# Causal linear attention with the values as weights, results that land turned, and an inverse made on ScalarE

**Trace summary.** The page is one execution under the profiler, slowest core; times in us unless marked ns, Lnnn a source line. Parts: engine busy times, 40 slices in busy tenths (PEclk is TensorE's granted clock), DMA queues, the critical chain, the costliest instruction groups (busy, mean ns, idle before and its releaser), DMA issues.

```text
span 948.6 us, 11340 instructions
## 1 busy us (share of the span) xinstructions
PE 915.8 (97%) x3178; PEld 487.3 (51%) x3178; DVE 641.1 (68%) x1296; ACT 449.9 (47%) x746; POOL 94.7 (10%) x87
## 2 busy tenths in 40 slices
PE   7999999999999999999999999999999999999998
PEld 2566656666566656666444444443443443344443
DVE  3555556556666667555454487899999999756665
ACT  3544333431434424342110142989898989884222
POOL 0000000000000000000000000233232323501000
PEclk9999999999999999999999999999999999999999
DMA  9200000000000000400255531000000000042333
GB/s 352 113 1 1 1 0 5 1 1 1 0 3 0 0 0 1 92 1 1 80 145 144 144 84 28 1 1 1 0 1 0 1 0 1 1 91 66 76 81 92
DMA packets 17504, 38.19 MB, mean 40 GB/s; under 512 B 2416, under 2 KB 2672, under 8 KB 16944
## 3 DMA queue, kind: packets, MB, share of 16 engines
q1 hardware_dynamic: 17456, 37.61, 14.2%
HBM read 36.16 MB, written 1.44 MB: 40 GB/s over the span
## 4 chain that ended last, share of the span: by engine, by line
PE 85%; DVE 5%; ACT 4%; issue 4%; DMA 1%; SPq 1%; POOL 0%; DVEq 0%; ACTq 0%; POOLq 0%
PE bank L395 11%; PE bank L403 6%; PE bank L513 6%; PE bank L520 5%; PE bank L387 5%; PE bank L655 5%; PE bank L603 4%; PE bank L781 3%; PE bank L763 3%; PE bank L435 3%; PE bank L418 3%; PE bank L417 3%; PE bank L644 3%; PE bank L769 3%; PE bank L405 3%
## 5 line engine op out<-in xcount | busy, mean ns | idle before, releaser
L949 ACT ACTIVATE feat<-bank 128x512 f32<-128x512 f32 x128 | 75.7, 597 | 178.5 <-PE bank L395 178.2
L395 PE MATMUL bank<-stack,wfeat 128*128 128x512 f32 x256 | 127.5, 603 | 0.7 <-DVE stack L1480 0.7
L1486 DVE TENSOR_TENSOR scores<-bank,consts 128x384 f32<-128x384 f32 x128 | 71.1, 555 | 55.8 <-PE bank L405 53.3
L403 PE MATMUL bank<-feat 128*128 128x256 f32 x256 | 83.8, 409 | 4.7 <-DVE scores L1486 4.7
L940 ACT ACTIVATE stack<-bank 64x512 f32<-64x512 f32 x64 | 37.8, 591 | 88.5 <-PE bank L387 88.5
L1575 DVE SCALAR_TENSOR_TENSOR hh<-bank,gb 128x512 f32<-128x512 f32 x64 | 44.1, 690 | 46.3 <-PE bank L513 45.3
L403 PEld LDWEIGHTS bank<-feat 128*128 128x128 f32 x256 | 40.4, 189 | 57.4 <-issue 36.8
L644 PE MATMUL bank<-wk,wrwkv 128*128 128x512 f32 x128 | 61.6, 602 | 5.3 <-ACT feat L1089 5.0
L513 PE MATMUL bank<-nrm,wmoe 128*128 128x512 f32 (+1 forms) x128 | 66.5, 606 | 0.0
L1492 DVE TENSOR_SCALAR den<-bank 128x4 f32<-128x4 f32 x64 | 10.4, 162 | 81.8 <-PE bank L418 81.8
L520 PE MATMUL bank<-hh,wmoe 128*128 128x512 f32 x128 | 64.5, 594 | 0.6 <-DVE hh L1575 0.6
(11 more groups left out here) (185 smaller groups left out, 1724.5 us busy)
## 6 DMA issues: line engine op xcount, KB each, us to landing
gb<-gates SPq DMA_DIRECT2D x96, 256.0 KB, 4.1
wrwkv<-in_wrwkv_dram SPq DMA_DIRECT2D x1, 3328.0 KB, 19.0
wgu<-in_wgu_dram SPq DMA_DIRECT2D x1, 1088.0 KB, 20.8
x<-in_x_dram SPq DMA_DIRECT2D x4, 256.0 KB, 4.2
wmoe<-in_keys_dram SPq DMA_DIRECT2D x1, 1024.0 KB, 9.9
wmoe<-in_vals_dram SPq DMA_DIRECT2D x1, 1024.0 KB, 11.7
out_dram<-x SPq DMA_DIRECT2D x4, 256.0 KB, 6.3
wdn<-in_wdn_dram SPq DMA_DIRECT2D x1, 576.0 KB, 21.7
```

Of the source, the lines that this page charges most:

```text
L395: pe.matmul(bank[FEAT[f % 2]][:, :], wfeat[:, h, :], stack[:, s, h, :], start=True, stop=True).then_inc(S["feat_done"], 1)
L403: pe.matmul(bank[SC][:, 0:T], fk[:, b * T:b * T + P], fq[:, b * T:(b + 1) * T], start=True, stop=True)
L949: act.activation(feat[:, p % 2, (f // 2) % 2, f % 2, :], bank[FEAT[f % 2]][:, :], ACT.Exp).then_inc(S["feat_exp"], 1)
L1486: dve.tensor_tensor(scores[:, i, :], bank[SC][:, 0:3 * P], causal, ALU.mult).then_inc(S["masked"], 1)
```

**Timings so far.**

| | before |
|---|---|
| time, median of 3 runs | 951.77 us (951.53 to 952.59) |
| the profiled execution | 950.43 us, span 948.6 us |
| PE / DVE / ACT busy | 97% / 68% / 47% |
| PE busy in the stretch 60 to 130 us (attention, group 1) | 69.62 of 70 us |
| PE busy in the stretches 130 to 200, 220 to 300, 300 to 400 us | 68.14 of 70, 77.82 of 80, 98.02 of 100 us |
| DVE / ACT busy in the stretch 60 to 130 us | 41.56 / 21.34 us |
| first value projection starts (group 1) | 15.75 us |
| first q projection of group 1 / of group 2 starts | 23.73 us / 129.69 us |
| start to start of the products of scores and values, 65 columns each | 0.22 us |
| start to start of a score tile's two matmuls, 256 and 128 columns | 0.43 to 0.53 and 0.22 us |

**Reference program.**

```python
x = x + attention(layernorm(x))     # x: (8, 256, 128); H = 16 heads, HD = 64, NF = 128 features
x = x + moe0(layernorm(x))
x = x + rwkv_layers(x)
x = x + moe1(x)
...
def attention(x):                                  # first block, the only one that the change touches
    q, k, v = heads(x @ Wq), heads(x @ Wk), heads(x @ Wv)
    qp = exp(q @ W_feat - 0.5 * sum(q * q)) / sqrt(NF)
    kp = exp(k @ W_feat - 0.5 * sum(k * k)) / sqrt(NF)
    # causal: S_t = sum_{s<=t} kp_s v_s^T, z_t = sum_{s<=t} kp_s
    y_t = (qp_t @ S_t) / (qp_t . z_t + 1e-6)
    return y.reshape(B, T, H * HD) @ Wo
```

**Patch.** The values become the weights: 64 value columns and 64 columns of ones side by side (for the other head of a pair the ones come first), and the masked scores are streamed, 256 and 128 columns. The result lands with channels on the partitions: the numerator in 64 rows and the denominator, repeated, in the other 64 rows of the head's bank. The turn, its copy and the reciprocal on DVE are gone. ACT makes the inverse as exp(-ln(den)) in three operations, and DVE makes a Newton step of it in five: `excess` (two), `scale` (two), `correct` (one). All three lists of the loop are in a new order; the last output projection of a group moves into the next group's first iteration, and the first projections of a group into the tail of the group before. The tail's value evictions are divided between DVE and ACT. In the opening the first group's norm is written straight to the projection's operand, the values wait for their own weights alone, and two matmuls on zeros run before the first input arrives. The first two expert matmuls come ahead of the last output projection.

```diff
 PE
+                    pe.wait_ge(S["scaled"], 8 * g + p)
                     for h in range(2):
                         sc = scores[:, 2 * b + h, :]
-                        pe.matmul(o, sc[:, 0:P], v_aug[:, 2 * b, 2 * p + h, :], start=True, stop=True)
-                        pe.matmul(o, sc[:, P:2 * P], v_aug[:, 2 * b, 2 * p + h, :], start=True, stop=False)
-                        mm = pe.matmul(o, sc[:, 2 * P:3 * P], v_aug[:, 2 * b + 1, 2 * p + h, :],
+                        o = bank[AV[h]][:, b * T:(b + 1) * T]
+                        v0, v1 = (v_aug[:, 2 * b + i, p, h:h + 2, :].rearrange("p a e -> p (a e)") for i in range(2))
+                        pe.matmul(o, v0, sc[:, 0:T], start=True, stop=False)
+                        mm = pe.matmul(o[:, P:T], v1, sc[:, T:T + P], start=False, stop=True)
-                def turn(p):
...
+                for p in range(NP):
+                    c, d = p >= 1, p >= 2
+                    if first or p > 0:
+                        proj(g, p, 0, first)
+                    if c:
+                        score(p - 1, 0)
+                    if first or p > 0:
+                        proj(g, p, 1, first)
+                    if side and p == 0:
+                        project_out(j, NP - 1)
+                    if c:
+                        score(p - 1, 1)
+                    features(p, 0, 0)
+                    if side and p == 2:
+                        turn_gates(j, E0, OUT)
+                    if c:
+                        score(p - 1, 2)
+                    features(p, 0, 1)
...
+                    if c:
+                        score(p - 1, 3)
...
+                    features(p, 1, 0)
+                    if c:
+                        attend(p - 1, 0)
+                        attend(p - 1, 1)
+                    if d:
+                        project_out(g, p - 2)
+                    features(p, 1, 1)
...
+                for i in range(4):
+                    score(NP - 1, i)
+                    if ahead:
+                        values(g + 1, i)
+                attend(NP - 1, 0)
+                attend(NP - 1, 1)
+                project_out(g, NP - 2)
+                if ahead:
+                    for k in range(NT, 2 * NT):
+                        values(g + 1, k)
+                    for s in range(2):
+                        proj(g + 1, 0, s, False)
 ACT
+                def log_sums(p):
+                    act.wait_ge(S["av_done"], 16 * g + 2 * p + 2)
+                    act.wait_ge(S["scaled"], 8 * g + p)
+                    for h in range(2):
+                        rows, dens = slice(64 * h, 64 * h + 64), slice(64 - 64 * h, 128 - 64 * h)
+                        act.activation(rden[rows, :], bank[AV[h]][dens, :], ACT.Ln, bias=den_eps[dens, :],
+                                       scale=math.exp(-DEN_SHIFT)).then_inc(S["inv_logged"], 1)
+                def invert_sums(p):
+                    act.wait_ge(S["inv_logged"], 16 * g + 2 * p + 2)
+                    act.activation(rden, rden, ACT.Exp, bias=den_shift, scale=-1.0).then_inc(S["inv_ready"], 1)
...
                     squares(p, 0)
+                    if p >= 2:
+                        log_sums(p - 2)
+                        invert_sums(p - 2)
+                    squares(p, 1)
+                    exps(p, 0)
...
+                    exps(p, 1)
...
                     if side and p == 1:
                         gate_exp(j, E0)
 DVE
-                def normalise(p, b):
-                def copy_yt(p):
+                def excess(p, h):
+                    dve.wait_ge(S["inv_ready"], 8 * g + p + 1)
+                    dve.wait_ge(S["yt_copied"], 8 * g + p)
+                    dve.scalar_tensor_tensor(out=off[rows, :], in0=bank[AV[h]][dens, :], scalar=DEN_EPS,
+                                             in1=rden[rows, :], op0=ALU.add, op1=ALU.mult)
+                def scale(p, h):
+                    dve.wait_ge(S["wo_done"], 8 * g + p)
+                    ins_ = dve.scalar_tensor_tensor(out=yt[rows, :], in0=bank[AV[h]][rows, :], scalar=-1.0,
+                                                    in1=rden[rows, :], op0=ALU.mult, op1=ALU.mult)
+                    if h == 1:
+                        ins_.then_inc(S["scaled"], 1)
+                def correct(p):
+                    dve.wait_ge(S["scaled"], 8 * g + p + 1)
+                    dve.scalar_tensor_tensor(out=yt[:, :], in0=off, scalar=-2.0, in1=yt[:, :],
+                                             op0=ALU.add, op1=ALU.mult).then_inc(S["yt_copied"], 1)
...
+                for p in range(NP):
+                    c, d = p >= 1, p >= 2
+                    copy_odd(p, 0)
+                    if side and p == 0:
+                        add_attention(j)
+                    if c:
+                        mask(p - 1, 0)
+                    square_odd(p, 0)
+                    if side and p == 1:
+                        norm_group(norm_moe0(j), SIDE0, group(nrm, j))
+                    if c:
+                        mask(p - 1, 1)
+                    if d:
+                        excess(p - 2, 0)
+                        excess(p - 2, 1)
+                    if side and p == 2:
+                        copy_gates(j, E0, OUT)
+                    if c:
+                        mask(p - 1, 2)
+                    if d:
+                        scale(p - 2, 0)
+                        scale(p - 2, 1)
+                    copy_odd(p, 1)
+                    if c:
+                        mask(p - 1, 3)
+                    square_odd(p, 1)
+                    if side and p == 1:
+                        copy_logits(j, E0, K0, OUT)
+                    if d:
+                        correct(p - 2)
+                    if side and p == 1:
+                        choose(j, E0, K0)
+                        weigh(j, E0)
 the opening, PE
+            pe.wait_ge(S["warm_ready"], 1)
+            for _ in range(2):
+                pe.matmul(bank[PROJ[0]][:, :], WARM[:, 0:P], WARM, start=True, stop=True)
...
+            pe.wait_ge(S["wv_in"], 16)
+            values(1, 0, first=True)
+            values(1, 1, first=True)
+            variance_first(4)
+            for k in range(2, 2 * NT):
+                values(1, k, first=True)
             pe.wait_ge(S["ln_normed"], NG)
+            pe.wait_ge(S["masks_in"], 16)
+            pe.wait_ge(S["wqk_in"], 32)
```

More of the change, by code:

```diff
@@ L45 @@
 DEN_EPS = 1e-6 * NF
+DEN_SHIFT = 30.5
 NORM_EPS2 = 1e-24
@@ L59 @@
 PER_GROUP = [
-    (2 * NT, ["v_done", "v_evac"]),
-    (NP, ["yt_done", "yt_copied", "wo_done"]),
-    (16, ["proj_done", "stack_odd", "stack_even", "odd_copied", "av_done", "ynormed",
+    (2 * NT, ["v_done"]),
+    (NT, ["v_evac", "v_evac2"]),
+    (NP, ["inv_ready", "scaled", "yt_copied", "wo_done"]),
+    (16, ["inv_logged", "proj_done", "stack_odd", "stack_even", "odd_copied", "av_done",
          "up_done", "h_done", "down_done"]),
-    (32, ["feat_done", "feat_exp", "score_done", "masked", "den_ready"]),
+    (32, ["feat_done", "feat_exp", "score_done", "masked"]),
     (C1, ["g_done", "silu_done", "su_done", "h1_done", "down1_done"]),
@@ L155, in two_blocks @@
         hh = sb("hh", [P, 3, G])
+        rden, off = hr[:, 0, :], hr[:, 1, :]
         minus_half = sb("minus_half", [P, E1])
@@ L167, in two_blocks @@
         eps, ln0_w, ln0_b, floor, floor_less, eps_sq = (vec[:, L, i:i + 1] for i in range(6))
+        den_eps, den_shift = (vec[:, L, i:i + 1] for i in (6, 7))
         def group(buf, g):
@@ L294, in two_blocks, with evicted, first_center, first_var @@
         twice = lnsq[:, 3, :]
+        EVICTED_BY = {True: "VVVVSSSS", False: "VSVSVVSS"}
+        def evicted(g, k, first):
+            who = EVICTED_BY[first]
+            name = "v_evac" if who[k] == "V" else "v_evac2"
+            return S[name], NT * g + who[:k + 1].count(who[k])
+        WARM = stack[:, 0, 0, :]
+        def first_center(g):
+            return bank[g + 1]
+        def first_var(g):
+            return bank[7 - g % 2]
         def norm_moe0(j):
@@ L347, in turn_gates, with center_first, variance_first, values @@
                 mm.then_inc(S["gt_done"], 1)
-            pe.wait_ge(S["const_in"], 16)
-            for g in range(1, NG + 1):
+            def center_first(g):
                 pe.wait_ge(S[f"x_in_{g}"], 16)
[L352 to L366, removed]
+                pe.matmul(first_center(g)[:, :], center, group(x, g), start=True, stop=True).then_inc(S["ln_centered"], 1)
+            def variance_first(g):
+                pe.wait_ge(S["ln_squared"], g)
+                if g > 2:
+                    pe.wait_ge(S["ln_logged"], g - 2)
+                pe.matmul(first_var(g)[:, :], mean, lnsq[:, g - 1, :], start=True, stop=True).then_inc(S["ln_var"], 1)
+            PROJ, FEAT, SC, AV, OUT = (0, 1), (2, 3), 4, (5, 6), 7
+            def values(g, k, first=False):
                 if k == 0:
@@ L373, in values @@
                 else:
```

(237 more changed lines are left out.)

53 lines of the change are left out of this document (12 added, 41 removed).

**Outcome.** Slower: a run takes 1.4% more time than it did.

The changed kernel takes 964.65 us (963.67 to 968.02) against 951.65 us for the kernel before on the same chip: a ratio of 1.0145, 95% interval 1.0133 to 1.0158. It is slower by 13 us. The profiled span is 962.5 us against 948.6, 13.9 us longer.

A forecast was written before the change was run, and what follows sets the result against it. Attention was taken as PE-bound before, with a costlier new wait at the fourth score after. Pairs lose about 9 us, gates 1 a group, group 1 loses 3 and regains 5; stated sum about 6 us slower: 957 us, range 938 to 966.

The forecast's parts named there:

- the ends of the groups: Where one group ends and the next begins: forecast to come out nearly even.
- the addition of its own terms: Whole kernel: the forecast losses and gains were summed to about 6 us slower, 957 us.
- The gain on TensorE: Each pair in attention: only the turn's 0.44 us goes, products gain nothing, PE's own work falls to about 11.55 us.
- A full pair: Attention pair: the fourth score can start only after 6.5 us, so about 12.5 us, 0.5 us more than before.
- 18 such pairs in groups 2 to 4: Full attention pairs of groups 2 to 4: together they lose about 9 us.
- the later gates: Second iteration's gates, exponential now behind all feature exponentials: hold up the following iteration by 1 us a group.
- Group 1: Loses 3 us in six full pairs, wins back 5: q projection some 3.5 us earlier, first two iterations shorter.

**Why the prediction was right in its direction and short in its size.**

The cause of the slowdown is the Newton step of the inverse and where its chain lies. In each pair of heads ScalarE does the squares, then two logs and an exponential of an earlier pair, VectorE then two operations of the Newton step, and only then the third mask, for which the fourth score, and with it TensorE, waits 0.67 us. With the step's three VectorE operations left out, and all else kept, the kernel took 939.80 us instead of 964.65, and a pair 11.71 us instead of 12.49, against 11.96 before the change; all of the 0.78 us came back between the third and the fourth score, 1.63 us from start to start instead of 2.42. VectorE is not full in this: in group 1 it was busy for 24.3 of 37 us. That a chain sets the pace was shown from both sides: with the logs moved into ScalarE's idle time ahead of the last feature exponential, a pair fell to 12.06 us and the kernel to 958.85; with the third mask moved ahead of the two operations, the wait went over to the products and a pair rose to 13.02 us, the kernel to 983.99. No run kept the step and lost the wait, so whether some other order of the lists hides it stays open.

Two steps of the prediction failed: the ends of the groups, which it put at nothing, and the addition of its own terms. The rest held to within 2 us. Point by point:

- The gain on TensorE was forecast as the turn alone, 0.44 us a pair, since the products would cost what they cost before. Right for the products, which took 2.62 us a pair after and 2.57 before. But with no wait in the way, the Newton step being left out, a pair took 11.71 us, where 11.55 was forecast: 0.25 us less than before, not 0.41. Where the rest went is not shown.
- A full pair (iterations 2 to 7 of a group) was forecast to take 12.5 us, because the fourth score could start only 6.5 us into it. Measured: 12.49 and 6.56 us.
- 18 such pairs in groups 2 to 4 and the later gates were forecast to lose 9 and 3 us together. Measured: 7.1 in iterations 3 to 7 and 3.3 in the iteration with the gates, 10.4 together, so 1.6 less. The gates did what was forecast: in group 2 VectorE waited 2.62 us for their exponential, and a score then 1.57 us for its mask.
- Group 1 was forecast to lose 3 in its pairs and win 5 by the opening and its first two iterations. Measured: +3.2, and -2.7 and -1.1, so 1.2 less was won. The first value projection starts at 12.51 us instead of 15.75, but 8.5 us pass from there to the q projection, where 8.0 passed before: a variance matmul of 0.86 us now stands among the values. Most of the shortfall belongs to this one execution: in the traces of the other three changed kernels, whose opening is the same, the values start at 11.44 to 11.80 us and the q projection comes 3.5 to 3.8 us earlier than before, close to the forecast 3.5.
- The ends of the groups were forecast as nearly even, without a sum. This is the term that failed: together they cost 4.35 us. Iteration 1 of groups 2 to 4 gave back 1.3, the three ends of a group with the iteration 0 that follows lost 2.0, and the end of the last group 3.65. There nothing hides the chain. Before, 2.4 us passed from the first operation of the normalisation (452.00) to the last output projection (454.39); after, 5.75. With the Newton step left out, the three ends with their iteration 0 took 69.9 us (71.6 before, 73.5 after the change) and the last one 27.7 (26.4 and 30.1): the step is all of the loss at the three and 2.4 of the 3.65 us at the last.

The last end of the kernel before, timeline:

```profile
452.00 0.16 DVE L1492 TENSOR_SCALAR den<-bank 128x4 f32<-128x4 f32 x1 [1.64 <-PE bank L418]
...
454.39 1.36 PE L435 MATMUL bank<-yt,wo 128*128 128x512 f32 x2 [0.78 <-DVE yt L1506]
```

The last end of the kernel after, timeline:

```profile
463.31 1.39 ACT L982 ACTIVATE hr<-bank,vec 64x512 f32<-64x512 f32 x2 [7.36 <-PE bank L437]
463.97 1.88 PE L523 MATMUL bank<-nrm,wmoe 128*128 128x512 f32 x4
464.73 0.72 ACT L988 ACTIVATE hr<-hr,vec 128x512 f32<-128x512 f32 x1
465.48 1.39 DVE L1556 SCALAR_TENSOR_TENSOR hr<-bank,hr 64x512 f32<-64x512 f32 x2 [4.03 <-ACT hr L988]
466.89 1.39 DVE L1562 SCALAR_TENSOR_TENSOR yt<-bank,hr 64x512 f32<-64x512 f32 x2
468.31 0.69 DVE L1570 SCALAR_TENSOR_TENSOR yt<-hr,yt 128x512 f32<-128x512 f32 x1
469.06 1.13 PE L407 MATMUL bank<-yt,wo 128*128 128x512 f32 x2 [3.21 <-DVE yt L1570]
```

The two expert matmuls moved ahead of the projection cover 1.9 us of it, and PE stands for 3.2.

- The sum was also drawn wrongly. The terms as they were written (full pairs of groups 2 to 4, gates, full pairs of group 1, what group 1 wins back) come to 9 + 3 + 3 - 5 = 10 us, and the prediction gave 6. So the predicted 957 us fell 4 us short by its own addition and about 4 more by the ends (-1.3 + 2.0 + 3.65). The two other misses, 1.6 us less lost in the pairs and 1.2 less won in group 1, nearly cancel, which is luck. With them the 10 us become the 14 of the two spans. The mechanism of the pairs holds; the total does not.

**What to carry to other kernels.**

When a result's shape is turned to save one engine a small step, write down the chain of single operations that the new shape asks of the other engines, and find what stands behind each of them in its engine's list: here a turn of 0.44 us on TensorE was saved in each pair for 2.1 us of logs and exponential and 3.5 us of VectorE, and it was enough that a part of these lay in the way of a mask. Moving one item in one list shows whether a wait is the fault of an order or of a chain: if the wait only changes its place, as here from 0.67 us ahead of a score to 1.07 us ahead of the products, the chain is too long. And look at the end of a software pipeline by itself, because there every operation of such a chain is on the path.

The Trainium skill's page "Perfetto Trace Analysis", in the section "Identifying the Most-Contended Engine", calls matmul busy time a poor measure of how near a kernel is to its limit. This case agrees: PE was 97% busy both in the kernel before, of 951.65 us, and in that without the Newton step, of 939.80. What showed where the changed kernel lost its time was the idle time ahead of a single line, 26.1 us against 4.7 before.

**What the runs showed of the hardware.**

Behind the idle time at the end of the attention, some matmuls ran slowly. Busy us by stretch of the kernel after (length, PE, PEld, DVE, ACT, POOL, granted clock, DMA share, GB/s):

```profile
469.00:471.00 2.00, 1.16 (x3) 0.33 (x3) 0.78 (x3) 0.00 (x0) 0.00 (x0) 1.00 0.00 0
471.00:473.00 2.00, 2.00 (x3) 0.94 (x4) 1.11 (x2) 0.15 (x1) 0.00 (x0) 0.56 0.00 0
473.00:476.00 3.00, 3.00 (x6) 1.25 (x5) 0.69 (x1) 0.94 (x2) 0.00 (x0) 0.72 0.66 174
```

PE had waited 3.21 us, done one projection, and waited 0.78 us. Then the granted clock was 0.56 over two us, which is mostly the lower of its two levels (1.2 and 2.4 GHz), and the norm's matmul took 472.61 - 470.97 = 1.64 us from its start to the next one's, where such a matmul takes 0.86 elsewhere. The three matmuls from 470.97 to 475.34 lost 1.8 us in this way. The kernel before paid the same once, at the same place, with waits of 0.99 and 0.78 us ahead of it: its first two expert matmuls took 3.2 us together, 1.5 more than at full clock, at a granted clock of 0.66 between 455 and 460 us. So the slow matmuls explain little of the difference, about 0.3 us. The Trainium skill's page "TensorE: Matmul & The Clock Gate" (section "What's actually happening") states that the array runs at 1.2 GHz until activity releases the gate; the two traces agree with that in the 0.86 and 1.64 us.
